# A tuned eight-core layer stack: four small moves in the order of its normalizations, its GpSimd work and its last projection

## The diff under test

`normalize_act` takes a range of tiles, and the ternary layer's two norms on ScalarE (the second half's own, and the first half's for the attention) run two tiles in each of two steps where four ran in one. In the second expert layer the level operations begin at step 6 (LEAD + 1) instead of 12, and the scaling of the weights at step 18 instead of 20. In the own tokens' projection TensorE first multiplies x by the identity into the sum's bank; VectorE takes the statistics from the bank, and ScalarE writes x. In every ternary step the two matmuls with the high parts stand ahead of the two with the low parts; the own ternary layer's first gate waits for each part of x alone.

```diff
--- before.py
+++ after.py
@@ -476,12 +476,12 @@
             pool.wait_ge(self.rstd_ready, n + 1)
             pool.tensor_tensor(self.shift[:, cols], self.small[0][:, cols], self.small[6][:, cols], ALU.mult).then_inc(self.shift_ready, 1)
 
-    def normalize_act(self, act, n):
+    def normalize_act(self, act, n, first=0, last=None):
         rstd = self.small[6]
         act.wait_ge(self.shift_ready, self.by_act.index(n) + 1)
         if n:
             act.wait_ge(self.xt_ready, KD * n)
-        for j in range(self.tpc):
+        for j in range(first, self.tpc if last is None else last):
             t = self.tpc * n + j
             act.activation(self.XN[:, j, :], self.X[:, t, :], ACT.Identity, bias=self.shift[:, t:t + 1],
                            scale=rstd[:, t:t + 1]).then_inc(self.xn_ready, 1)
@@ -945,7 +945,7 @@
                 beside.add("pool", s, lambda pool, i=i: self.levels(pool, i))
 
 
-def ternary_ffn(k, ctx, work, X, PS, XH, XL, WQ, C, hs, norm, stat_done, beside, out, NCH, CH, begun=(), room=None):
+def ternary_ffn(k, ctx, work, X, PS, XH, XL, WQ, C, hs, norm, stat_done, beside, out, NCH, CH, begun=(), room=None, later_low=False):
 
     nc = k.nc
     LAG = 2
@@ -989,13 +989,15 @@
     def tensor(pe):
         def up(s):
             n, c, b = s // FC, s % FC, s % 2
-            if c == 0 and norm is not None:
-                norm.wait(pe, n)
+            for ready in (norm.hi_ready, norm.lo_ready) if c == 0 and norm is not None and not later_low else ():
+                pe.wait_ge(ready, KD * (n + 1))
             if s >= 2:
                 pe.wait_ge(h_ready, s - 1)
             for off, bank, done in ((0, b, gate_ready), (FFH, 2 + b, up_ready)):
-                for d in range(KD):
-                    for q, src in enumerate((XH, XL)):
+                for q, src in enumerate((XH, XL)):
+                    for d in range(KD):
+                        if later_low and s == 0 and off == 0:
+                            pe.wait_ge((norm.hi_ready, norm.lo_ready)[q], d + 1)
                         mm = pe.matmul(PS[:, bank, 0:CH], GU[:, d, cols_at(off + c * P, P)],
                                        src[:, d, n * CH:(n + 1) * CH],
                                        start=(d == 0 and q == 0), stop=(d == 1 and q == 1))
@@ -2631,7 +2633,8 @@
 
         beside.add("dve", s + 1, lambda dve: norm.stats(dve, 0))
         beside.add("pool", s, lambda pool: norm.rstd(pool, 0))
-        beside.add("act", s + 2, lambda act: norm.normalize_act(act, 0))
+        for i in range(2):
+            beside.add("act", s + 2 + i, lambda act, i=i: norm.normalize_act(act, 0, 2 * i, 2 * i + 2))
         for d in range(KD):
             beside.add("pe behind ups", s + 4, lambda pe, d=d: norm.turn(pe, 0, d))
             beside.add("act", s + 4, lambda act, d=d: norm.high(act, 0, d))
@@ -2860,8 +2863,8 @@
 
     TURN, SUM, NORM = (0, 2), (1, 3), (6, 7)
 
-    def __init__(self, k, PS, out, norm):
-        self.out, self.norm = out, norm
+    def __init__(self, k, PS, out, norm, before):
+        self.k, self.out, self.norm, self.before = k, out, norm, before
         self.turn_banks, self.sum_banks = ([PS[:, b, :] for b in banks] for banks in (self.TURN, self.SUM))
         norm.banks = tuple(PS[:, b, :] for b in self.NORM)
 
@@ -2876,9 +2879,13 @@
             act.activation(self.out.OT[:, t, d, :], self.turn_banks[t][:, d * P:(d + 1) * P], ACT.Copy).then_inc(self.out.copied, 1)
 
     def project(self, pe, d):
+        if d == 0:
+            pe.wait_ge(self.before, TPC // 2)
         for t in range(OWN):
+            if d == 0:
+                pe.matmul(self.sum_banks[t][:, 0:D], self.out.C["identf"][:, :], self.out.X[:, t, :], start=True, stop=False)
             pe.wait_ge(self.out.copied, OWN * d + t + 1)
-            mm = pe.matmul(self.sum_banks[t][:, 0:D], self.out.OT[:, t, d, :], self.out.Wo[:, d, :], start=(d == 0), stop=(d == 1))
+            mm = pe.matmul(self.sum_banks[t][:, 0:D], self.out.OT[:, t, d, :], self.out.Wo[:, d, :], start=False, stop=(d == 1))
             if d == 1:
                 mm.then_inc(self.out.y_ready, 1)
 
@@ -2894,14 +2901,18 @@
 
         def scalar(act):
             self.copy(act, 1)
+            for t in range(OWN):
+                act.wait_ge(out.stat_done, t + 1)
+                act.activation(out.X[:, t, :], self.sum_banks[t][:, 0:D], ACT.Copy).then_inc(out.added, 1)
             for d in range(KD):
                 norm.high(act, 0, d)
 
         def vector(dve):
             for t in range(OWN):
-                out.add(dve, t, self.sum_banks[t])
-                out.stats(dve, t)
+                dve.wait_ge(out.y_ready, t + 1)
+                dve.bn_stats(self.k.stats[:, t, :], self.sum_banks[t][:, 0:D]).then_inc(out.stat_done, 1)
             norm.stats(dve, 0)
+            dve.wait_ge(out.added, OWN)
             norm.normalize(dve, 0)
             for d in range(KD):
                 norm.low(dve, 0, d)
@@ -2934,7 +2945,8 @@
         for_ffn.banks = (PS[:, 5, :], PS[:, 4, :])
         beside.add("dve", 2, lambda dve: for_ffn.stats(dve, 1))
         beside.add("pool", 1, lambda pool: for_ffn.rstd(pool, 1))
-        beside.add("act", 3, lambda act: for_ffn.normalize_act(act, 1))
+        for i in range(2):
+            beside.add("act", 3 + i, lambda act, i=i: for_ffn.normalize_act(act, 1, 2 * i, 2 * i + 2))
         for d in range(KD):
             beside.add("pe behind ups", 6, lambda pe, d=d: for_ffn.turn(pe, 1, d))
             beside.add("act", 6, lambda act, d=d: for_ffn.high(act, 1, d))
@@ -2944,10 +2956,10 @@
         fold.place_scale(beside, feature_work, 6)
         feat.place(beside, for_squared, FC + 1, NCH * FC)
         first = ternary_ffn(k, ctx, work, X, PS, XH, XL, WQ, C, fs, for_ffn, for_squared.stat_done, beside, None, NCH, CH, begun_rows, added)
-        own_half = OwnOut(k, PS, out, for_own)
+        own_half = OwnOut(k, PS, out, for_own, first.added)
         attention, attended = squared_attention(k, ctx, PS, C, L, for_squared, feat, QX, KT, VA, O, first.added, own_half)
         own = own_half.engines(attended)
-        last = ternary_ffn(k, ctx, work, X, PS, XH, XL, WQ, C, fs, for_own, None, Beside(), out_x, 1, OC)
+        last = ternary_ffn(k, ctx, work, X, PS, XH, XL, WQ, C, fs, for_own, None, Beside(), out_x, 1, OC, later_low=True)
         with k.nc.Block() as block:
 
             @block.sync
@@ -3006,8 +3018,8 @@
         pe.wait_ge(route.nab_ready, NCH)
         fs.norms(pe, lambda a, c, d: sq[:, d, cols_at(a * FFH + c * P, P)], C["triangle"][:, P - 1:P], bank)
 
-    LEVEL_STEP = LEAD + 7
-    SCALE_STEP = LEVEL_STEP + 4 * (proj.pieces - 2)
+    LEVEL_STEP = LEAD + 1
+    SCALE_STEP = LEAD + 13
 
     def late_level(pool, n):
         pool.wait_ge(k.products, LEVEL_STEP + n)
```

## What the kernel has to compute

```python
x = x + 0.5 * moe(layernorm(x)); x = x + softmax_attention(layernorm(x)); x = x + 0.5 * moe(layernorm(x))
x = x + 0.5 * ternary(layernorm(x))
x = x + squared_attention(layernorm(x))      # (... @ Wo.T)
x = x + 0.5 * ternary(layernorm(x))

def ternary(x):
    gate, up = split(x @ ternary_quant(w_gate_up).T)      # groups of 64: sign x mean |w|, or 0
    h = silu(gate) * up
    return rms_norm(h) @ ternary_quant(w_proj).T
```

## Where the time went without the edit

| | us |
|---|---|
| median of three runs (568.97 to 602.14) | 570.24 |
| the profiled execution's own time | 571.6 |
| its span, the slowest core (core 6) | 569.8 |
| spans of the eight cores | 565.0 to 569.8 |
| TensorE busy in the span | 508.2 (89%) |
| VectorE, ScalarE, GpSimd busy | 427.7, 356.9, 188.0 |

### Profiler output for the unedited kernel

How to read it: one execution, slowest core, us unless ns; L and a number is a source line. 1 busy time by engine, 2 the same in 40 slices (tenths; PEclk the granted TensorE clock), 3 DMA queues, 4 the chain that set the end, 5 groups by cost and what they waited for, 6 DMA issues and landing times. The chain is left out here.

```text
span 569.8 us, 10277 instructions; the slowest of 8 cores (565.0 to 569.8 us)
## 1 busy us (share of the span) xinstructions
PE 508.2 (89%) x3814; PEld 250.0 (44%) x3814; DVE 427.7 (75%) x921; ACT 356.9 (63%) x528; POOL 188.0 (33%) x225
## 2 busy tenths in 40 slices
PE   2889998978899999999999998989988988999965
PEld 2446555521322232332234354645664654845544
DVE  6877997657989799999996548878866874673244
ACT  2757765332568587788787884663545876776624
POOL 1011004010048486576656500054413554100013
PEclk9999999966559799999999999999999999999979
DMA  8770000033210000000000000000005200000000
GB/s 232 266 222 2 1 2 0 1 83 109 63 32 1 1 2 1 1 2 3 2 2 2 1 1 1 1 1 1 1 1 144 97 1 0 1 1 2 3 0 18
DMA packets 16288, 18.63 MB, mean 33 GB/s; under 512 B 7992, under 2 KB 13784, under 8 KB 15984
## 3 DMA queue, kind: packets, MB, share of 16 engines
q1 hardware_dynamic: 14688, 17.26, 10.4%
q10 hardware_dynamic: 1552, 0.73, 0.5%
HBM read 16.34 MB, written 1.57 MB: 31 GB/s over the span
## 5 line engine op out<-in xcount | busy, mean ns | idle before, releaser
L1753 DVE TENSOR_REDUCE maxima<-banks 128x1 f32<-128x512 f32 x256 | 159.3, 680 | 17.9 <-PE banks L1589 16.3
L1725 ACT ACTIVATE pt<-banks 128x1024 f32<-128x1024 f32 x128 | 129.1, 1025 | 40.9 <-PE banks L1611 37.0
L1589 PE MATMUL banks<-k_stack,q_stack 48*128 48x512 f16 x256 | 90.2, 430 | 3.7 <-DVE maxima L1753 2.8
L1626 PE MATMUL banks<-pt,v_aug 128*32 128x256 f32 x1024 | 82.1, 402 | 0.0
L1611 PE MATMUL banks<-q_stack,k_stack 58*128 58x512 f16 x256 | 71.6, 403 | 0.0
L1589 PEld LDWEIGHTS banks<-k_stack,q_stack 48*128 48x128 f16 x256 | 21.0, 95 | 72.2 <-DVE maxima L1753 48.8
L1802 POOL TENSOR_TENSOR pt<-pt,own 128x512 f32<-128x512 f32 x32 | 40.6, 1277 | 23.6 <-ACT pt L1725 23.6
L693 PE MATMUL banks<-x_high,w 128*128 128x512 f16 x104 | 39.5, 379 | 2.7 <-DVE moe_s L787 2.7
L2068 PE MATMUL banks<-x_high,w 128*128 128x512 f16 x104 | 39.4, 379 | 1.2 <-DVE w_gate_up L2160 1.2
L1626 PEld LDWEIGHTS banks<-pt,v_aug 128*32 128x32 f32 x1024 | 21.7, 110 | 40.6 <-issue 29.6
L2068 PE MATMUL banks<-x_low,w 128*128 128x512 f16 x104 | 39.4, 379 | 0.0
(11 more groups left out here) (403 smaller groups left out, 1005.9 us busy)
## 6 DMA issues: line engine op xcount, KB each, us to landing
w<-in_w SPq DMA_DIRECT2D x3, 832.0 KB, 12.2
w_gate_up<-in_w_gate_up SPq DMA_DIRECT2D x1, 2048.0 KB, 8.8
v_aug<-in_zeros SPq DMA_DIRECT2D x4, 512.0 KB, 8.4
q_stack<-qk_parts SPq DMA_DIRECT2D x18, 64.0 KB, 2.2
w_proj<-in_w_proj SPq DMA_DIRECT2D x1, 1024.0 KB, 10.3
q_stack<-in_zeros SPq DMA_DIRECT2D x2, 512.0 KB, 6.2
k_stack<-qk_parts SPq DMA_DIRECT2D x12, 48.0 KB, 2.0
x<-in_x ACTq DMA_DIRECT2D x2, 256.0 KB, 4.8
```

The lines of the kernel that those rows point to most:

```text
L1589: pe.matmul(PS[:, bank["max", a], :], QS[rows, pair, half * CH + i * P:half * CH + (i + 1) * P], KS[rows, pair // 2, kh * CH:(kh + 1) * CH ...
L1626: mm = pe.matmul(PO[32 * g:32 * g + 32, cols], VA[:, ev % NKV, key_tile(r), :], PT[:, r % PT_BUF, g, cols], start=(st == 0 and piece == 0) ...
L1725: act.activation(PT[:, r % PT_BUF, 2 * j:2 * j + 2, :], PS[:, 2 * j:2 * j + 2, :], ACT.Exp).then_inc(exp_done, 1)
L1753: dve.tensor_reduce(M[:, p, e * TPC + i:e * TPC + i + 1, kh], PS[:, bank["max", a], :], X_AX, ALU.max).then_inc(max_done, 1)
```

## Forecast, written ahead of the run

TensorE was taken to bound the kernel where fed, with gains only in its waits and the serial passage ahead of the last layer. Terms -1.0, 0, +0.8, -0.8 and -0.6 sum to -1.6 us: 568.6 us, range 565.3 to 570.8.

## Measured

The edit saved 0.62% of the run time.

The changed kernel takes 567.41 us against 570.46 us before (medians of six runs each), ratio 0.9938 with a 95% interval of 0.9918 to 0.9958: 2.4 to 4.7 us less. The middle of that interval is 3.5 us. Each kernel had one slow execution (602.14 and 601.95 us), which is in these two medians but not in the ratio; without it the medians are 566.96 and 570.24 us, 3.3 us apart. The profiled execution took 567.0 us, its cores 562.5 to 565.2 us.

The account below looks back on a forecast made before the run.

Parts of the forecast that it names:

- The low end of the range: Own passage: 565.3 us, set by a clock that stays up, 2.6 us more gain, chance one in four.
- Normalization in two steps: Ternary layer: two tiles a step start the silu TensorE waits for 1.04 us earlier; -1.0 us.
- The other normalization: Ternary layer, one step ahead of a turn needing all four tiles: ScalarE's total stays the same, no gain.
- GpSimd's level operations: Level operations moved earlier: GpSimd has idle time in both places and nothing waits for them; 0.
- GpSimd slowing VectorE: Part of the slower case, 571.5 us: early levels slow VectorE beside the late attention work.
- Own tokens added by identity matmuls on TensorE: Own passage: two f32 identity matmuls join two of the same shape, right ahead of the next turn; +0.8 us.
- two additions less on VectorE: Own passage: additions of 0.44 and 0.33 us leave VectorE; -0.8 us.
- The first gate's matmuls with the high parts: Own layer: first gate ends one matmul, not four, behind the last low part; three of 0.22 us, -0.6 us.
- The clock: Own passage: 0.8 us less idle time may keep the clock up; 2.6 us more gain, one in four, outside the sum.
- its rivals: Other cases: clock stays up, 2.6 us, one in four; delayed last turn, slowed VectorE and lost ternary gain, 571.5 us.

## Afterwards

### Why the prediction was right in its range and short by half

Forecast were 568.6 us and a gain of 1.6 us; measured are 567.41 us and a gain of 3.05 us by the medians. The outcome has no single cause: three gains of about the same size make 2.8 us in the traces. The parts are 0.72 us in the second expert layer, where VectorE's routing no longer stands behind GpSimd operations; 0.98 us in the first ternary layer, where ScalarE's normalizations no longer hold back a silu; and 1.10 us in the own tokens' passage and layer, by an earlier start of the first gate and a shorter stretch at 1.2 GHz. Two of them were forecast, one at its size and one too small; the third was forecast as nothing. The low end of the range, 565.3 us, had been set for a clock that stays up, which did not come; that the unforeseen 0.72 us found room in it is luck.

**Normalization in two steps, forecast -1.0 us: right.** Four normalizations on ScalarE took 2.08 us ahead of a silu, and TensorE waited 1.26 us behind it. With two per step the wait is 0.28 us. With the four put back in one step alone, the first ternary layer's first four steps took 13.29 us again instead of 12.31. The other normalization gave nothing, as forecast: its later stretches are the same to 0.01 us either way.

**GpSimd's level operations (they finish two weight pieces) at an earlier step, forecast 0 because GpSimd has idle time in both places and nothing waits for them: this step failed.** It looked for who waits for GpSimd and not at who runs beside it. The prediction did name GpSimd slowing VectorE, but only as a risk of the new place; the old place already paid for it. VectorE's small routing operations took 0.48 us when a GpSimd operation was running, ending 0.05 us behind it, and 0.18 us when none was. TensorE waited for work that stands behind that routing: three of its waits became 0.30 us shorter and one 0.18 us longer. With the level operations alone back at their old step, the seven steps of the second expert layer in which the routing runs took 23.98 us instead of 23.26. With them put back but at half width (half of two pieces left unfinished), so that each ended just ahead of the routing, they took 23.08 us. The Trainium skill, "GPSIMD Engine Reference", section "Key points", says that GpSimd shares its SBUF interfaces with VectorE, with contention for VectorE instructions in a 2-port performance mode or with two SBUF inputs. The traces agree: the slowed operations (`tensor_tensor` and `scalar_tensor_tensor` on 32 columns, and one f32 subtraction, 0.86 instead of 0.68 us) all read two tensors from SBUF, and the product that reads one of its two from the bank took 0.69 us beside GpSimd and without it. They add that the order counts: where the f32 subtraction began first it kept its 0.68 us, and the GpSimd operation took 1.53 us instead of 1.15.

**Own tokens added by identity matmuls on TensorE, forecast +0.8 us, and two additions less on VectorE, -0.8 us: right.** They measured +0.74 and -0.79 us. The statistics took 0.43 and 0.44 us from the bank, as from x. The two additions had taken 0.43 and 0.41 us; the 0.33 us in the forecast is the part of the second that the chain of waits shows. With the addition alone back on VectorE, the two stretches took 7.71 us together against 7.66 us.

**The first gate's matmuls with the high parts of x ahead of those with the low parts, forecast three matmuls of 0.22 us, -0.6 us: the end of the first gate is right, its worth at the end of the layer is not.** Undoing the order alone moved the second step back by 0.71 us, but at equal clock only 0.23 to 0.33 us of that was left at the last up matmuls. The matmuls moved forward ran at 1.2 GHz (0.22 us each). On the cores compared the low stretch ended at the same place behind the turn with and without the order, so without it the same work ran behind that end, at twice the rate, and less than half of the 0.71 us is kept.

**The clock, left out of the sum with one chance in four of 2.6 us: mis-sized, a partial gain was not among its cases.** The stretch at 1.2 GHz did not vanish, it halved: 6.8 us on all eight cores before, 3.4 us on all eight after, and where it had begun ahead of the norm's turn on seven of the eight cores, it now began behind the turn on all. The norm's turn to the last up matmul took 13.22 us before and 12.17 us after. Of these 1.05 us the order accounts for 0.23 to 0.33, so by difference 0.7 to 0.8 us came with the clock. The Trainium skill, "TensorE: Matmul & The Clock Gate", Part 1, says that "the default state is throttled, and activity releases the throttle"; the traces agree as far as they go, since the clock fell during or up to 1.2 us behind the time in which TensorE had idled for the statistics (3.8 us before, 3.0 us after) and rose while the gate and up matmuls ran.

The prediction tied the clock to the shorter idle time alone. The runs show a second hand in it, which neither the prediction nor its rivals had: the clock fell 215.0 to 215.1 us behind the first matmul of the second expert layer in the kernel before and in the changed one alike, and the two gains in earlier layers moved the turn 1.70 us ahead against that place. With the level operations put back the clock fell 0.30 us behind the turn instead of 1.0, and with the normalizations in one step again at the turn itself. The own tokens' part counts too: with the addition back on VectorE the clock fell 1.5 to 2.4 us ahead of the turn on six cores and stayed low for 6.8 us there, and with the low parts beside the high ones again four cores had 6.8 us. Over the five kernels that have both, the identity matmuls and the high parts first (40 cores), the 37 cores whose clock fell behind the turn or at most 0.20 us ahead of it had 3.4 us, and the three where it fell 0.24, 0.65 and 0.73 us ahead had 6.8 us. Why the length changes there, and why it did so at 1.0 us behind the turn with the low parts beside the high ones, stays open, and so does the split of the 0.7 to 0.8 us among the parts.

One consequence is that the parts add up along the path, but a part undone alone does not cost its full share at the end. From the second expert layer to the end the changed kernel took 234.53 us; with the level operations put back 234.77, with the normalizations in one step 235.08, with the addition on VectorE 234.91, and with the low parts beside the high ones 234.7 to 234.8 us on four cores and 236.1 to 236.2 us on four.

The traced parts add up to 2.8 us; the measured 2.4 to 4.7 us holds that. Whether more than 2.8 us is real was not tried.

### What to carry to other kernels

An engine that nobody waits for can still cost time on the critical path: before work on GpSimd is called free, look at how long VectorE's operations with two SBUF inputs take beside it and without it, and place it where VectorE has none. A burst of side work ahead of a step's first operation is best cut to what the following wait can hide. When a serial passage leaves TensorE idle, cost the change once with the clock up and once with it down, let part of the difference into the sum, and ask where the passage will lie against the fall of the clock once the layers ahead of it are shorter.

### What the runs showed of the hardware that was not expected

- A VectorE operation on 32 columns with two SBUF inputs, 0.18 us by itself, took 0.48 us when begun 1.1 us into a GpSimd operation of 1.53 us, and ended 0.05 us behind it. A VectorE operation of 0.69 us with two SBUF inputs (128x512, bf16) took 1.35 us when 0.80 us of a GpSimd operation was left at its start, and 1.51 us when 0.96 us was left. In the other order the GpSimd operation is the slowed one: 1.15 us with no VectorE operation ahead of it, 1.53 us when it began 0.16 us into the f32 subtraction, which kept its 0.68 us; at half width 0.67 and 1.05 us.
- The same passage at the same place in the program had a low-clock stretch of 3.4 us on some cores and 6.8 us on others in one execution (four and four with the low parts beside the high ones), which made 12.4 to 12.5 against 13.8 us of it.
- The slowest core can be one with one more low-clock stretch in the softmax attention. In the eight traces six of the 64 cores had 6.8 us at 1.2 GHz that began at 185 to 189 us. Their stretch ahead of the second expert layer took 233.9 to 236.8 us, against 230.6 to 234.1 us on the others. Four of them were the slowest core of their execution, two by 3 us and more (569.8 us before; 569.0 us with the levels put back).
- An edit in one layer changed the time of a later one with the same code: with the level operations of the second expert layer put back, the own ternary layer at the end of the kernel took 11.74 us instead of 12.17 us, because it lay otherwise against the fall of the clock.
